# Two softmax attentions: scores in fp32r over stacked high and low parts

**Trace summary.** One profiled execution on the slowest core, in us unless ns is written; L12 is line 12 of the kernel. 1 busy time (PEld: TensorE's weight loads), 2 busy tenths in 40 slices (PEclk: granted clock), 3 DMA queues, 4 the chain that ended last, 5 costly groups with the idle time before them and its releaser, 6 DMA issues. The chain is left out here.

```text
span 2826.7 us, 41904 instructions
## 1 busy us (share of the span) xinstructions
PE 2446.0 (87%) x13880; PEld 1683.2 (60%) x13880; DVE 1451.7 (51%) x4299; ACT 754.3 (27%) x1295; POOL 694.2 (25%) x891
## 2 busy tenths in 40 slices
PE   7999994786999999759489999999999748888885
PEld 3444444663656566547377888888888624444454
DVE  4565556336564747443553333333334666556556
ACT  2444442440101101234222222222222103233321
POOL 0000004223443545343211222222221001122210
PEclk8999995898999999869789999999999768898887
DMA  5920005223000000142400000000000000000000
GB/s 183 331 87 0 0 0 185 90 79 114 1 0 0 0 0 0 60 167 87 147 1 16 16 1 16 16 16 1 16 1 1 27 0 1 1 0 1 1 0 30
DMA packets 70437, 119.71 MB, mean 42 GB/s; under 512 B 4688, under 2 KB 61520, under 8 KB 68240
## 3 DMA queue, kind: packets, MB, share of 16 engines
q1 hardware_dynamic: 63472, 99.15, 10.9%
q0 software_dynamic: 6816, 18.69, 1.8%
HBM read 61.37 MB, written 56.44 MB: 42 GB/s over the span
## 5 line engine op out<-in xcount | busy, mean ns | idle before, releaser
L856 PE MATMUL banks<-back 32*128 32x512 f32 (+3 forms) x1088 | 351.7, 589 | 33.5 <-DVE back L866 31.6
L1720 PE MATMUL banks<-lin_parts 128*128 128x512 f32 x1152 | 308.1, 413 | 19.0 <-DVE lin_parts L1976 15.6
L1093 ACT ACTIVATE back<-banks 128x1024 f32<-128x1024 f32 (+3 forms) x256 | 219.1, 863 | 299.1 <-PE banks L977 298.9
L1911 DVE TENSOR_TENSOR lin_rows<-banks,back 128x512 f32<-128x512 f32 x128 | 88.5, 691 | 390.5 <-PE banks L1733 390.5
L977 PE MATMUL banks<-back 32*128 32x512 f32 (+3 forms) x1024 | 268.1, 568 | 5.7 <-ACT back L849 4.0
L1720 PEld LDWEIGHTS banks<-lin_parts 128*128 128x128 f32 x1152 | 213.4, 194 | 76.1 <-issue 31.5
L856 PEld LDWEIGHTS banks<-back 32*128 32x128 f32 x1088 | 140.9, 198 | 173.2 <-DVE back L866 82.1
L870 DVE TENSOR_REDUCE back<-banks 128x1 f32<-128x512 f32 x272 | 175.5, 685 | 101.5 <-PE banks L856 98.4
L2041 POOL TENSOR_TENSOR lin_rows<-lin_rows,back 128x256 f32<-128x256 f32 x112 | 82.7, 739 | 453.3 <-ACT back L1874 451.8
L1514 POOL TENSOR_TENSOR lin<-lin 128x512 f32<-128x512 f32 x80 | 101.5, 1269 | 243.2 <-DVE lin L1451 243.2
L1327 PE MATMUL banks<-xt,back 128*128 128x512 f32 x320 | 150.2, 614 | 10.1 <-PEq L407 10.1
(11 more groups left out here) (274 smaller groups left out, 4656.9 us busy)
## 6 DMA issues: line engine op xcount, KB each, us to landing
sorted_rows<-empty_tile SPq DMA_DIRECT2D x16, 2064.0 KB, 19.7
moe<-ffn SPq DMA_DIRECT2D x16, 768.0 KB, 5.1
moe<-sorted_rows SPq DMA_DIRECT2D x78, 129.0 KB, 2.1
moe<-results SPq DMA_DIRECT2D x16, 512.0 KB, 4.9
back<-p_raw SPq DMA_DIRECT2D x8, 1024.0 KB, 4.9
lin_late<-p_late SPq DMA_DIRECT2D x2, 2048.0 KB, 10.7
back<-p SPq DMA_DIRECT2D x1, 3600.0 KB, 17.0
back<-p SPq DMA_DIRECT2D x2, 1792.0 KB, 8.2
```

The costliest lines, as they stand in the source:

```text
L856: nc.tensor.matmul(bank[:, 0:n], qs[head_rows[j], hg, qi * P:(qi + 1) * P], ks[head_rows[j], hg, 0:n], start=True, stop=True).then_inc(D.f ...
L1093: nc.scalar.activation(pt[:, (kt % 2) * 2 + pair, :, q0:T], two[:, :, q0:T], ACT.Exp, scale=0.25).then_inc(A.free.s, 2)
L1720: mm = nc.tensor.matmul(bank[:], wp[:, a, m, kd, r * P:(r + 1) * P], xp[:, b, x, kd, :], start=((a, x, kd) == (0, 0, 0)), stop=((a, x, kd) ...
```

**Starting point.**

| | before |
|---|---|
| time, median of 3 runs | 2831.32 us (2829.17 to 2832.49) |
| profiled execution: time / span | 2828.6 us / 2826.7 us |
| TensorE matmul busy | 2446.0 us (87%) |
| VectorE busy | 1451.7 us (51%) |
| ScalarE busy | 754.3 us (27%) |
| GpSimd busy | 694.2 us (25%) |
| mean granted TensorE clock | 0.908 |

**Computes.**

```python
h, dh = (N_HEADS, D_HEAD)
q = (x @ Wq.T).reshape(B, T, h, dh).transpose(0, 2, 1, 3)
k = (x @ Wk.T).reshape(B, T, h, dh).transpose(0, 2, 1, 3)
v = (x @ Wv.T).reshape(B, T, h, dh).transpose(0, 2, 1, 3)
att = jnp.einsum('bhqd,bhkd->bhqk', q, k) / jnp.sqrt(jnp.float32(dh))
p = jax.nn.softmax(att, axis=-1)
out = jnp.einsum('bhqk,bhkd->bhqd', p, v)
```

```python
absorbed_k = (W_q @ W_uk).reshape(H, DH, L)
c_kv = _layernorm(jnp.einsum('bsd,ld->bsl', x, Wd_kv), gamma, beta)
tmp = jnp.einsum('bshd,hdl->bhsl', q, absorbed_k)
scores = jnp.einsum('bhsl,btl->bhst', tmp, c_kv) / np.sqrt(DH)
scores = jnp.where(mask[None, None], scores, -jnp.inf)
attn = jax.nn.softmax(scores, axis=-1)
```

**Change tried.** Queries and keys are held in fp32r. A head's 32 partitions now carry its 16 features twice. For the queries, one operand (qa) has the high part in the upper half and the low part in the lower; the other (qb) has the high part in the upper half, and below it the rows of the negated maximum, now two of them. For the keys, ka has the high part in both halves, and kb has the low part above and two rows of ones below. A score is the sum of a pass qa x ka and a pass qb x kb in one PSUM bank. Scores are issued for two heads at a time: both first passes, then both second ones. ScalarE evacuates q and k in four copies (it took two), and GpSimd forms the parts in four operations. The q and k products move from the end of a group into its second key tile (the last in the third group of the causal layer), and turning the next batch's input and the latent's steps move one tile earlier. The stage's working memory is cut from 24576 to 22016 words per partition, beside a new region for the parts. The core of the diff:

```diff
-    qs = sb("qs", [P, HG, T])
-    ks = sb("ks", [P, HG, T])
+    parts = c.carve(c.parts, 0)
+    qa = parts("qa", [P, HG, T], F32R)
+    qb = parts("qb", [P, HG, T], F32R)
+    ka = parts("ka", [P, HG, T], F32R)
+    kb = parts("kb", [P, HG, T], F32R)
+    signed = parts("signed", [P, T], F32R)
+    max_hi = parts("max_hi", [P, NT, HJ], F32R)
+    q_low = sb("q_low", [P, T])
+    k_up = sb("k_up", [P, T])
+    k_hi = sb("k_hi", [P, T])
...
-    def keep_qk(act, it, hg):
+    def keep_qk(act, it, hg, k, first=False):
+        if not (first and k == 1):
+            act.wait_ge(c.qk_parts.s, c.qk_parts.at(it, k - 1))
         act.wait_ge(A.full.s, A.may_read(it, 2))
-        nc.scalar.activation(qs[:, hg, :], A.read("q", hg)[:], ACT.Identity)
-        nc.scalar.activation(ks[:, hg, :], A.read("k", hg)[:], ACT.Identity, bias=ones_row)\
-            .then_inc(A.free.s, 2)
-
-    def scores(pe, it, hg, qi, j):
+        q, key = A.read("q", hg), A.read("k", hg)
+        nc.scalar.activation(signed[:], q[:], ACT.Identity, scale=plus_minus)
+        nc.scalar.activation(q_low[:], q[:], ACT.Identity, scale=lower).then_inc(c.q_taken.s, 1)
+        nc.scalar.activation(ka[:, hg, :], key[:], ACT.Identity)
+        nc.scalar.activation(k_up[:], key[:], ACT.Identity, bias=ones_rows, scale=upper).then_inc(A.free.s, 2)
+
+    def split_qk(pool, it, hg, k):
+        pool.wait_ge(c.q_taken.s, c.q_taken.at(it, k))
+        nc.gpsimd.tensor_tensor(qa[:, hg, :], q_low[:], signed.bitcast(F32), ALU.add)
+        nc.gpsimd.tensor_tensor(qb[:, hg, :], signed.bitcast(F32), upper.to_broadcast([P, T]), ALU.mult)
+        pool.wait_ge(A.free.s, A.released(it, "k", hg))
+        nc.gpsimd.tensor_tensor(k_hi[:], ka[:, hg, :].bitcast(F32), upper.to_broadcast([P, T]), ALU.mult)\
+            .then_inc(c.k_masked.s, 1)
+        pool.wait_ge(c.k_masked.s, c.k_masked.at(it, k))
+        nc.gpsimd.tensor_tensor(kb[:, hg, :], k_up[:], k_hi[:], ALU.subtract).then_inc(c.qk_parts.s, 1)
+
+    def scores(pe, it, hg, qi, two):
         n = (qi + 1) * P if causal else T
-        pe.wait_ge(D.free.s, D.may_fill(it))
-        bank = D.fill("max", hg, qi, j)
-        nc.tensor.matmul(bank[:, 0:n], qs[head_rows[j], hg, qi * P:(qi + 1) * P], ks[head_rows[j], hg, 0:n],
-                         start=True, stop=True).then_inc(D.full.s, 1)
+        pe.wait_ge(D.free.s, D.may_fill(it, 2))
+        banks = [D.fill("max", hg, qi, j) for j in two]
+        mine = slice(qi * P, (qi + 1) * P)
+        for bank, j in zip(banks, two):
+            nc.tensor.matmul(bank[:, 0:n], qa[head_rows[j], hg, mine], ka[head_rows[j], hg, 0:n], start=True, stop=False)
+        for bank, j in zip(banks, two):
+            nc.tensor.matmul(bank[:, 0:n], qb[head_rows[j], hg, mine], kb[head_rows[j], hg, 0:n],
+                             start=False, stop=True).then_inc(D.full.s, 1)
...
-    def negate_max(dve, it, hg):
+    def negate_max(dve, it, hg, ve):
         dve.wait_ge(D.free.s, D.released(it, "max", hg, tiles[-1], MAX_ORDER[-1]))
-        nc.vector.tensor_scalar(slots[:, :, :, 0], mx, -1.0, None, ALU.mult).then_inc(c.max_ready.s, 1)
+        ve.link(nc.vector.tensor_scalar(max_hi[:], mx, -1.0, None, ALU.mult))
+        nc.vector.tensor_copy(slots[:, :, :, DH], max_hi.bitcast(F32))
+        nc.vector.scalar_tensor_tensor(out=slots[:, :, :, DH + 1], in0=mx, scalar=-1.0, in1=max_hi.bitcast(F32),
+                                       op0=ALU.mult, op1=ALU.subtract).then_inc(c.max_ready.s, 1)
...
-        nc.vector.tensor_tensor(qs[:, hg, :], qs[:, hg, :], bank[:], ALU.add).then_inc(D.free.s, 1)
+        nc.vector.tensor_tensor(qb[:, hg, :], qb[:, hg, :].bitcast(F32), bank[:], ALU.add).then_inc(D.free.s, 1)
...
-            pe.wait_ge(A.free.s, A.released(0, "k", 0))
+            pe.wait_ge(c.qk_parts.s, c.qk_parts.at(0, 1))
             for qi in tiles:
-                for j in MAX_ORDER:
-                    scores(pe, 0, 0, qi, j)
+                scores(pe, 0, 0, qi, MAX_ORDER[:2])
+                scores(pe, 0, 0, qi, MAX_ORDER[2:])
...
+    def qk_at(hg):
+        return NT - 1 if causal and hg == 2 else 1
...
-                    for j in (2 * pair, 2 * pair + 1):
-                        bank = A.fill("s", hg, kt, j)
-                        mm = nc.tensor.matmul(bank[:, q0:T], ks[head_rows[j], hg, kt * P:(kt + 1) * P],
-                                              qs[head_rows[j], hg, q0:T], start=True, stop=True)
+                    two = (2 * pair, 2 * pair + 1)
+                    banks = [A.fill("s", hg, kt, j) for j in two]
+                    keys = slice(kt * P, (kt + 1) * P)
+                    for bank, j in zip(banks, two):
+                        nc.tensor.matmul(bank[:, q0:T], ka[head_rows[j], hg, keys], qa[head_rows[j], hg, q0:T],
+                                         start=True, stop=False)
+                    for bank, j in zip(banks, two):
+                        mm = nc.tensor.matmul(bank[:, q0:T], kb[head_rows[j], hg, keys], qb[head_rows[j], hg, q0:T],
+                                              start=False, stop=True)
...
+                    if hg == 1 and kt == NT - 1:
+                        turn_xn(nc, c, pe, it)
                     if hg == 2 and kt == 0:
-                        turn_xn(nc, c, pe, it)
-                    if hg == 2 and kt == 1:
                         pe.wait_ge(D.free.s, D.released(it, "xt", 1))
                         w.project_latent(pe, it)
-                    if hg == 2 and kt == NT - 1:
+                    if hg == 2 and kt == 2:
                         w.turn_latent(pe, it)
+                    if kt == qk_at(hg):
+                        qk(pe, it, (hg + 2) % HG)
...
-                        if hg and kt == 0:
-                            pe.wait_ge(A.free.s, A.released(it, "k", after))
-                        scores(pe, it, after, tiles[kt], MAX_ORDER[0])
-                        scores(pe, it, after, tiles[kt], MAX_ORDER[1])
+                        if kt == 0:
+                            pe.wait_ge(c.qk_parts.s, c.qk_parts.at(it, hg))
+                        scores(pe, it, after, tiles[kt], MAX_ORDER[:2])
                         if (hg, kt) == (0, 1):
                             pe.wait_ge(A.free.s, A.released(it, "v", NT - 1))
                         if kt:
                             values(hg, kt - 1)
-                        scores(pe, it, after, tiles[kt], MAX_ORDER[2])
                         scores_t(hg, kt, 1)
-                        scores(pe, it, after, tiles[kt], MAX_ORDER[3])
+                        scores(pe, it, after, tiles[kt], MAX_ORDER[2:])
                         beside(hg, kt)
-                    qk(pe, it, (hg + 2) % HG)
...
-                    keep_qk(act, it, (hg + 2) % HG)
+                        if kt == qk_at(hg):
+                            keep_qk(act, it, (hg + 2) % HG, hg + 1)
...
+                            if kt == qk_at(hg):
+                                split_qk(pool, it, (hg + 2) % HG, hg + 1)
+                    else:
+                        if hg:
+                            spread(hg - 1)
+                        split_qk(pool, it, (hg + 2) % HG, hg + 1)
...
-            select[h * DH + d, h // 4, (h % 4) * HP + 2 + d] = 1.0
+            select[h * DH + d, h // 4, (h % 4) * HP + d] = 1.0
+            select[h * DH + d, h // 4, (h % 4) * HP + DH + d] = 1.0
...
+def twice(w_t):
+
+    return pad_heads(w_t, 0) + pad_heads(w_t, DH)
...
-        "ones_row": (p % 32 < 2).astype(f).reshape(P, 1), "first_slot": first_slot,
+        "plus_minus": np.where(p % HP < DH, 1.0, -1.0).astype(f).reshape(P, 1),
+        "lower": (p % HP >= DH).astype(f).reshape(P, 1), "upper": (p % HP < DH).astype(f).reshape(P, 1),
+        "ones_rows": ((p % HP >= DH) & (p % HP < DH + 2)).astype(f).reshape(P, 1), "first_slot": first_slot,
```

More of the change, by code:

```diff
@@ L832, in softmax_attention @@
     first_slot = c.small[:, c.at["first_slot"]:c.at["first_slot"] + HJ]
-    ones_row = c.small[:, c.at["ones_row"]:c.at["ones_row"] + 1]
+    plus_minus, lower, upper, ones_rows = (c.small[:, c.at[n]:c.at[n] + 1]
+                                           for n in ("plus_minus", "lower", "upper", "ones_rows"))
     A, D, O = c.A, c.D, c.O
@@ L887, in put_max @@
         bank = D.read("turn", hg)
-        nc.vector.tensor_tensor(qs[:, hg, :], qs[:, hg, :], bank[:], ALU.add).then_inc(D.free.s, 1)
+        nc.vector.tensor_tensor(qb[:, hg, :], qb[:, hg, :].bitcast(F32), bank[:], ALU.add).then_inc(D.free.s, 1)
     A.open(4)
     D.open(w.extra_uses + max_uses, whole=False)
-    c.first_step.open(w.links)
+    c.first_step.open(w.links + 1)
     c.max_ready.open(1)
+    c.q_taken.open(2)
+    c.k_masked.open(2)
+    c.qk_parts.open(2)
     if causal:
@@ L917, in _ @@
             act.wait_ge(c.s_small.s, 16)
-            keep_qk(act, 0, 0)
-            keep_qk(act, 0, 1)
+            keep_qk(act, 0, 0, 1, first=True)
+            keep_qk(act, 0, 1, 2, first=True)
         @block.vector
@@ L930, in _ @@
```

(46 more changed lines are left out.)

**Outcome.** New time over old: 1.0719, so slower.

| | before | after |
|---|---|---|
| time, median | 2831.9 us | 3035.42 us (3032.3 to 3037.74, 4 runs) |
| ratio to before | | 1.0719, 95% interval 1.0701 to 1.0738 |
| span of the profiled execution | 2826.7 us | 3035.8 us |
| TensorE matmul busy | 2446.0 us | 2497.7 us |
| GpSimd busy | 694.2 us | 859.6 us |

The kernel is 203.5 us slower. The page after: parts 1 and 2 (busy us and count of each engine; granted clock in tenths over 40 slices) and the fp32r group of the linear attention.

A forecast was written before the change was run, and what follows sets the result against it. TensorE was taken as the queue bounding the first attention, with VectorE hand-offs inside: 3.8 us less 1.3 us given back, 2.5 us x 16 groups = 40 us, plus 5 us causal, near 45 us; 2,786 us predicted, range 2,745 to 2,822.

The forecast's parts named there:

- the price of these surroundings: First attention: four ScalarE copies instead of two and moved q and k products give back 1.3 us per four-head group.
- The gain of the passes: First attention: key tiles fall from 4.55 to about 3.6 us, so 3.8 us less for a group of four heads.
- the give-back: First attention: extra ScalarE copies and q and k products (1.88 us) no longer covering the maxima's turn cost 1.3 us a group.
- The causal layer, 5 us gained: Causal attention: narrow tiles save half as much, scores already wait on VectorE's maxima; 5 us gained in all.
- both hand-offs: Causal layer: GpSimd's four operations, about 1.04 us each, queue with its masks; third group's late products delay the next scores.
- The 113.7 us: Causal attention: score matmuls already wait 113.7 us in all on VectorE's maxima, so faster passes gain little.
- The pairs of banks: Key tiles: three banks taken two at a time leave a hand-off in every pair, within tiles of about 3.6 us.
- The clock: Causal layer: a less busy TensorE gets a lower clock, costing some 40 us, in the forecast's slower case.
- The forecast's own way to a slower end: ScalarE and GpSimd delay each group 3 us more, lower clock costs causal layer 40 us; near 2,850 us; slower 0.11.

**Why the prediction was wrong.**

The main cause: the fp32r passes are faster, but what was built around them costs ten times what they bring. With the passes alone in the kernel before, the time fell from 2829.5 to 2806.65 us. Adding the moved q and k products brought 2855.0, two more ScalarE copies 2873.25, GpSimd's split with the longer negation of the maxima 2973.4, and the scores in pairs of banks 3035.4. So the steps are -23, +48, +18, +100 and +62 us, and the split is the largest. Their sizes hold for this order of adding them. Inside these steps TensorE's waits also lower its granted clock: with the waits filled by idle matmuls the changed kernel took 2985.95 us, 49 less.

The step of the prediction that failed is the price of these surroundings: 1.3 us given back for each group of four heads in the first attention, 21 us in 16 groups, and no price of their own in the causal layer, which was taken to gain 5 us in all. Over each layer's four batches of the profiled executions, the four added steps cost 115 us in the first attention (37, -2, 31 and 49) and 86 us in the causal one (6, 17, 65 and -2), while the passes by themselves brought -38 and +24 us. What is left of the steps lies outside these batches.

- **The gain of the passes, tiles of 3.6 us and 3.8 us less for a group, was sized too high.** That is 61 us in 16 groups. With nothing else moved, tiles took 3.77 us instead of 4.55, and a group 2.4 us less, 38 us in all. That this is near the 40 us forecast after the give-back is chance. In the changed kernel the tile without products takes 4.77 us, and no gain is left.
- **The give-back of 1.3 us a group was mis-sized.** It took the q and k products for 1.88 us, but that is the row of k alone; the two together take 3.8 us. They had covered the way of the last maximum through VectorE. Moved into the second tile they cost their time there, and at the group's end a bare wait remains: with passes and placement alone TensorE waited 45.0 us for the negated maxima, against 4.2 us with the products left where they were. The placement cost 48 us. With the split and the pairs, the give-back came to 7.2 us a group.
- **The causal layer, 5 us gained, lost 110.** The prediction named both hand-offs, the split in front of GpSimd's masks and the late products of the third group, and gave neither a price. The 113.7 us that it read as the score matmuls' wait for the maxima count their weight loads too; the matmuls alone stood 31.6 us. Four operations of 1.03 to 1.27 us make a chain of 4.6 us. In the trace TensorE stands 4.09 us for it at the start of each batch's fourth group, and the masks queue behind it: TensorE's matmuls for the values stood 31.2 us for GpSimd's masks, against 0.7 before. The step that holds GpSimd's split lengthened a causal batch from 105.9 to 123.6 us, and the four by 65 us. Two more ScalarE copies without a split lengthened the four by 17 us, which the spread of the runs leaves open. The GPSIMD Engine Reference of the Trainium skill (Performance versus the Vector engine) puts a two-input operation at about 2.6 cycles per element, and an estimate from it for 512 elements is 1.1 us; the rows agree, 1.03 to 1.27 us.
- **The pairs of banks were seen as a hand-off inside a tile of 3.6 us, and cost 62 us.** Two of three banks must be free before a pair may start, and the queue behind it holds. With single banks, and the scores in their old order, a batch of the first attention took 102.4 us instead of 116.1.
- **The clock was named as a danger for the causal layer only.** There it came already with the passes alone: 0.72 instead of 0.87 over the four batches, which took 24 us longer. The first attention had run at 1.00 in its third batch, with 2 us of idle time in 96. Changed, it idles for 17 us, the clock is 0.82, and after the bare wait at a group's end the values take 1.94 us instead of 1.06: that is 1.2 GHz instead of 2.4. TensorE: Matmul & The Clock Gate of the Trainium skill (Part 1) says that the throttled state is the default and activity releases it. The trace agrees: idle matmuls in the waits brought the values back to 1.07 us.
- **The forecast's own way to a slower end, ScalarE and GpSimd holding up each group by 3 us more and a lower clock, near 2,850 us, was right in kind and too small.** The hold-up in the first attention was 5.9 us a group above the give-back, and in the causal layer the step with the split alone cost 65 us, where 40 us were named for the clock.

The reason tested against this one, that the short passes themselves make the kernel slower through idle time and clock, does not explain the loss: alone they gained 23 us, and the changed surroundings with fp32 scores took 3062.86 us. In parts it holds: in the causal layer they cost 24 us alone, and in the first attention, once the surroundings were there, the four batches took 454.8 us with them and 443.2 us with fp32 scores, at clocks of 0.82 and 0.96.

What stays open: in the first attention the step with the split lengthens a batch from 92.6 to 102.4 us, though no mask waits there. Of these 9.8 us TensorE's busy time, for the same matmuls at a clock of 0.92 instead of 1.00, takes 6.8, and idle time 3.0, of which the wait for the longer negation is 0.9. Which of the waits brought the clock down was not tried.

**What to carry to other kernels.**

Price a faster inner operation together with what must prepare its operands: here the passes brought 23 us, and the split, the moved products, the copies and the pairs took 229. An engine that looks idle on the page (GpSimd, 25%) may still stand in a chain that TensorE waits for, so new work on it is priced by where it queues, not by its busy share. Work that covers a wait, as the q and k products covered the turn of the maxima, is not free to move, and a wait laid bare costs twice, once in itself and once in the clock after it.

**What the runs showed of the hardware.**

A VectorE operation can lengthen to the length of the GpSimd operation beside it. The timeline of the changed kernel with single banks, where GpSimd forms the parts, and then that of the kernel with two more copies, where GpSimd is idle:

```profile
297.06 2.34 DVE L209 TENSOR_SCALAR xn<-x,mv,rstd 128x256 f32 x4
```

```profile
297.22 1.38 POOL L873 TENSOR_TENSOR qk_parts<-back 128x512 fp32r<-128x512 f32 x1
```

```profile
271.25 1.37 DVE L209 TENSOR_SCALAR xn<-x,mv,rstd 128x256 f32 x4
```

The same four operations take 2.34 us beside GpSimd and 1.37 us without it. The first attention's 16 such operations with single banks (least, median and longest time in ns) show that it is one of the four that lengthens, to the length of the GpSimd operation:

```profile
L209 DVE TENSOR_SCALAR xn<-x,mv,rstd x16: 399/404/1376, 92.6 to 401.4; 128x256 f32 x16
```

SBUF — State Buffer in the Trainium skill (SBUF: two separate sides) says that the two engines share a pair of ports, which GpSimd or, for some of its operations, VectorE holds for a whole instruction; the trace agrees in these rows. It costs about 1 us of VectorE's time in a batch.
